# Reordering two dense sums, two quarters' dot products and two one-hot chunks in a fused attention and expert-lookup kernel

**Profile.** The page is one execution under the profiler, slowest core; times in us unless marked ns, Lnnn a source line. Parts: engine busy times, 40 slices in busy tenths (PEclk is TensorE's granted clock), DMA queues, the critical chain, the costliest instruction groups (busy, mean ns, idle before and its releaser), DMA issues.

```text
span 1101.8 us, 20965 instructions
## 1 busy us (share of the span) xinstructions
PE 933.4 (85%) x6426; PEld 718.2 (65%) x6426; DVE 892.6 (81%) x4728; ACT 555.9 (50%) x1434; POOL 783.1 (71%) x787
## 2 busy tenths in 40 slices
PE   8886657799988699998689997789997879998898
PEld 5443345568775568784568775568786557876798
DVE  2785959879888969888959888969987977977886
ACT  2113335457365547455446545546645546735684
POOL 1177777777777778776778777777777777777750
PEclk9898759699988889998879997969997969999999
DMA  2033335378755369764368774349774338876596
GB/s 96 18 108 108 103 105 156 101 255 291 237 182 158 104 226 300 236 205 151 104 193 304 240 228 148 108 139 311 260 251 147 104 101 281 283 235 215 169 354 216
DMA packets 98690, 207.46 MB, mean 188 GB/s; under 512 B 19473, under 2 KB 24338, under 8 KB 98578
## 3 DMA queue, kind: packets, MB, share of 16 engines
q0 software_dynamic: 36864, 100.71, 30.7%
q1 hardware_dynamic: 61138, 105.15, 28.0%
q10 hardware_dynamic: 576, 0.26, 0.1%
HBM read 204.87 MB, written 1.18 MB: 187 GB/s over the span
## 4 chain that ended last, share of the span: by engine, by line
PE 48%; DVE 28%; ACT 8%; issue 7%; POOL 4%; DMA 4%; SPq 1%; DVEq 0%; ACTq 0%
PE X L1085 16%; PE ACC L1033 10%; PE A L1059 7%; DVE gd L784 4%; POOL rows L425 4%; PE X L1074 4%; DVE stage L773 4%; DVE top_i L707 4%; DMA stage<-in_down_t 4%; ACT rows L474 3%; PE A L1166 3%; DVE stage L772 3%; DVE top L704 3%; DVE rows L678 2%; PE B L1147 2%
## 5 line engine op out<-in xcount | busy, mean ns | idle before, releaser
L425 POOL DMA_INDIRECT rows<-in_table,idx x768 | 777.9, 1013 | 274.9 <-issue 230.6
L474 ACT ACTIVATE rows<-rows,vals 128x128 f32<-128x128 f32 x768 | 234.1, 393 | 11.4 <-DVE vals L686 11.4
L1074 PE MATMUL X<-q2Td,stage 128*128 128x128 f32 x1536 | 197.1, 284 | 28.1 <-ACT stage L493 17.3
L1074 PEld LDWEIGHTS X<-q2Td,stage 128*128 128x128 f32 x1536 | 184.7, 195 | 40.1 <-issue 22.9
L1059 PE MATMUL A<-stage 64*128 64x128 f32 x1344 | 120.4, 337 | 79.0 <-issue 60.8
L678 DVE CUSTOM_DVE_ANT_0 rows<-rows,qin 128x128 f32<-128x128 f32 x768 | 167.4, 287 | 24.3 <-DMA rows<-in_table,idx 24.3
L1085 PEld LDWEIGHTS X<-stage,gd 128*128 128x128 f32 x1536 | 174.8, 192 | 4.9 <-issue 4.8
L1033 PE MATMUL ACC<-rows,ident 128*128 128x512 f32 x352 | 177.6, 647 | 0.0
L1085 PE MATMUL X<-stage,gd 128*128 128x128 f32 x1536 | 177.0, 275 | 0.0
L483 ACT COPY gd<-A 128x512 f32<-128x512 f32 x168 | 89.4, 592 | 162.8 <-PE A L1059 162.0
L1059 PEld LDWEIGHTS A<-stage 64*128 64x128 f32 x1344 | 106.3, 237 | 97.7 <-issue 75.9
(11 more groups left out here) (151 smaller groups left out, 844.9 us busy)
## 6 DMA issues: line engine op xcount, KB each, us to landing
stage<-in_down_t SPq DMA_DIRECT2D x192, 256.0 KB, 4.9
stage<-in_up_t SPq DMA_DIRECT2D x192, 256.0 KB, 3.9
rows<-in_table,idx POOLq DMA_INDIRECT x768
h<-in_txt SPq DMA_DIRECT2D x16, 64.0 KB, 4.4
gd<-in_patches SPq DMA_DIRECT2D x1, 768.0 KB
out<-res SPq DMA_DIRECT2D x10, 64.0 KB
gd<-in_wq_ffn SPq DMA_DIRECT2D x1, 512.0 KB, 6.5
gd<-in_keys SPq DMA_DIRECT2D x1, 512.0 KB, 7.0
```

The source lines that it names most:

```text
L425: nc.gpsimd.indirect_dma_start(rows[:, k, :], None, table, bass.IndirectOffsetOnAxis(ap=idx[:, j, k:k + 1], axis=0)).then_inc(s_rows[c], 16)
L474: ins = nc.scalar.activation(up, up, ACT.Copy, scale=vals[:, k:k + 1])
L1074: last = mm(X[:, s % 2, n * P:(n + 1) * P], w[:, n, :], q2Td[:], start=True, stop=True)
```

**Starting point.**

| what | value |
|---|---|
| median of three runs | 1098.57 us (1097.96 to 1100.51) |
| the profiled execution: its own time, its span | 1103.59 us, 1101.8 us |
| busy, share of the span | PE 85%, DVE 81%, POOL 71%, ACT 50% |
| L425 gathers, POOL | 768, 1013 ns each; idle before them 274.9 us, 230.6 of it issue |
| L678 dots, DVE | 768, 287 ns each; idle before them 24.3 us, for rows |
| L772, L773 one-hots, DVE | 384 each, 296 and 360 ns |
| L1085 dense sums, PE | 1536, 275 ns each |
| group 2: L1085 at 455.87 us, five slices | 4.63 us |
| group 2: L846 mask on DVE | 491.39 us, lasts 1.22 us |
| group 2: the onT copy L539 on ACT | 503.95 us, lasts 0.28 us |
| granted clock of TensorE, 456 to 486 us and 486 to 514 us | 1.00 and 0.76 |

**Reference program.**

```python
h = concatenate([tok(x, W, b), txt], axis=1)
h = h + attn(layernorm(h))            # weights 1 + s + s*s/2, causal
q_tok = layernorm(h)
qh = q_tok @ Wq.T + bq
sub_scores = einsum('nhcf,hcef->nhce', qh, keys)
s, idx = top_k(sub_scores, 8)         # two half searches per head
best_s, best_pos = top_k(all sums of the two halves, 8)
indices = all_idx[best_pos]           # 64 rows per token
v = gelu(einsum('nd,nhkd->nhk', q_tok, w_down[indices])) * softmax(best_s)
h = h + einsum('nhk,nhkd->nd', v, w_up[indices])
```

**Modification.** In the dense step, place 2 (ahead of the search's transpose) gets three slices of dense sums instead of five, and place 4 (behind the scores) nine instead of seven. The VectorE step has a new place for one-hots between the mask's `factors` and the attention output; the old places 1 and 2 become 2 and 3. The first gathered step's one-hots go 2, 2, 1, 3 instead of 2, 3, 3 to these places; the second's stay where they were. With `both`, in the first gathered step, the dots of its second quarter (the next tile's first) stand right behind those of its first, ahead of one-hots and mask.

```diff
-        HOTS = [[2, 3, 3, 0, 2, 2, 0, 0], [3, 1, 0, 0, 0, 0, 0, 0]]
+        HOTS = [[2, 2, 1, 3, 2, 2, 0, 0], [3, 0, 1, 0, 0, 0, 0, 0]]
-        SUM = [5, 4, 5, 0, 7, 0, 2, 9]
+        SUM = [5, 4, 3, 0, 9, 0, 2, 9]
...
                 if three[0]:
                     dots(*three[0])
+                if both:
+                    dots(*three[1])
                 if before is not None:
                     softmax(f - 1, wts[:, before, :])
                 hots(0)
...
                 if three[0]:
                     factors(*three[0])
+                hots(1)
                 weighs(0)
-                if three[1]:
+                if three[1] and not both:
                     dots(*three[1])
...
                 norms(1)
-                hots(1)
+                hots(2)
                 weighs(1)
...
-                hots(2)
+                hots(3)
                 weighs(2)
...
                      ahead=f + 1,
+                     both=j == 0,
```

More of the change, by code:

```diff
@@ L830, in step @@
             def step(f, t, three, patch=None, dense=None, hots=nothing, weighs=nothing, ahead=None,
-                     before=None, at_start=None, at_middle=None, norms=nothing):
+                     before=None, at_start=None, at_middle=None, norms=nothing, both=False):
                 src = h0[:, f % H0_BUF, :]
@@ L936, in gathered_step @@
                      weighs=spread(weigh, i, WEIGHED) if j else nothing,
-                     ahead=f + 1,
+                     ahead=f + 1, both=j == 0,
                      at_start=(lambda: result_dense(i - 1)) if j == 0 and i > 0 else None,
```

**Forecast.** VectorE, TensorE and GpSimd's gathers were taken to run nearly level in the middle groups. Terms of 2.5 + 0.2 + 0.9 + 0.8 = 4.4 us later at the end went with a forecast of 1102.5 us, between 1095.5 and 1108.

**After the run.** Change in run time: +1.1%.

| kernel | median, us | its runs | ratio to before, 95% interval |
|---|---|---|---|
| before | 1099.51 | 1097.96 to 1100.51 | |
| changed | 1111.32 | 1108.83 to 1115.01 | 1.0111 [1.0075, 1.0147] |

The change makes the kernel 1.1% slower, 11.8 us by the medians. The profiled executions span 1101.8 and 1111.4 us, 9.6 us apart; that of before, with 1103.6 us, was slower than its median, so this difference is the smaller one.

A forecast was written before the change was run, and what follows sets the result against it.

The forecast's parts named there:

- Two dense sums behind the scores: Dense step: search starts 1.8 us earlier, but TensorE's work before the transposes stays and the softmax waits for ScalarE; counted 0.
- The moved dots wait for rows, so that one-hots start 3.8 us later: First gathered step, VectorE: with about 1.1 us of landing, dots end near 491.3; one-hots and mask start 3.8 us later.
- Ready one-hots give 3.3 us back: First gathered step: TensorE's 2.70 us wait behind the attention output goes; 3.3 us return before ScalarE has copied the transposed output.
- About 0.2 us left per group: First gathered step: what remains per group of the later one-hots against the 3.3 us that come back.
- GpSimd stops about 2.5 us in each of groups 1 to 4: Landing to first-quarter sum takes 2.5 us longer than GpSimd's next 16 gathers; stops before were 0, 2.34, 1.57, 1.70 us.
- Group 0's delay of some 6 us is taken up by slack: Group 0: the change delays its own step by some 6 us, which slack against the gathers should take up.
- way to the faster side: Rows land before the dots need them: 1.1 us paid against 3 us won per group, 1093 us; chance of faster 0.22.

**Why the prediction was wrong.**

The forecast was 1102.5 us, 3.9 above the 1098.6 us known for the kernel before, with 1108 as the upper end; measured were 1111.3 us, 11.8 above 1099.5. The main cause is the dots of the second quarter, moved ahead of one-hots and mask in the first gathered step. With the dots alone put back the kernel took 1087.5 us (ratio 0.9921), and with nothing but the dots moved 1124.3 us (1.0249). The forecast had this loss in kind, but charged 4.4 us for it. Two of its steps failed: GpSimd's stops were put at 2.5 us in each of groups 1 to 4 and measured 3.02 to 5.51 us, and group 0's delay was put at nothing, while 7.5 us of it were still there when the same stage of group 1 began.

**Two dense sums behind the scores: counted 0, right.** Alone they gave a ratio of 0.9998 [0.998, 1.0016]. The longest wait of the search shrinks by 1.8 us, from 3.6 to 1.8, and the longest of the softmax after it for ScalarE grows from 1.6 to 3.2.

**The moved dots wait for rows, so that one-hots start 3.8 us later: right in kind, uneven in size.** Before, VectorE waited for rows in group 0 only; after, 8.21, 1.51, 3.60, 2.08 and 5.91 us in groups 0 to 4. One-hots start 2.7, 4.7, 3.3 and 7.1 us in groups 1 to 4 after ScalarE has written their numbers (in group 2 at 499.33 against 494.60 us), and 19.0 us in group 0. One term was too small: the landing of a gather was put at 1.1 us behind the end of its GpSimd instruction, and the chain of waits shows 2.68 us from its start, about 1.7 us from its end.

**Ready one-hots give 3.3 us back: right in size.** From the first one-hot to ScalarE's copy of the transposed output the group-2 step took 16.5 us before (487.48 to 503.95) and 13.4 us after (499.33 to 512.70). In groups 1 to 4 that is 3.1, 3.1, 2.5 and 4.3 us. With the dots put back, the one-hots' new place and the neutral sums together are worth 0.8%.

**About 0.2 us left per group: mis-sized.** The forecast's own figures, 3.8 less 3.3, leave 0.5 us. The stage from the dense step's last transposes to the transpose ahead of the next scores changed by -0.8, +2.3, +0.6 and +3.9 us in groups 1 to 4, 6.0 us in all. In group 2 the sum is 4.7 us of late one-hots, less 3.1 us won, plus 0.7 us because the sum after the projection takes 6.06 instead of 5.33 us, which was taken as unchanged. TensorE had been idle 3.31 us ahead of the projection, and the granted clock over that sum was 0.59 instead of 0.67: it ran more of the time at the lower of its two levels, 1.2 GHz. Over the whole stage the clock was not lower (0.76 against 0.74), so it explains this term and not the loss. With rows ready, 1.1 us of lateness went with a stage clock of 0.79 instead of 0.92, and 16 matmuls took 2.08 us at a granted clock of 0.51 instead of 1.16 us at 1.00. The Trainium skill, "TensorE: Matmul & The Clock Gate", section "Part 1: The HAM clock gate", has the clock gate pass all pulses or half of them by how busy the array has recently been; 1.8 times the duration at half the clock agrees.

**GpSimd stops about 2.5 us in each of groups 1 to 4: right in kind, too small.** It stops 3.02, 3.96, 4.06 and 5.51 us, 16.6 us against 5.6 before, where the forecast had 10.0, that is 4.4 more. The loop was seen rightly (landed rows, dots, one-hots, scaling, sum, next gathers). By the trace it lasts 21.8 to 22.9 us from landing to GpSimd's next gather (in group 2, 497.60 to 520.49), and GpSimd has gathers for only 16.4 to 18.9 us of it. The forecast took the difference as 2.5 us in every group; it is 3.0 to 5.5 us, most in group 4.

**Group 0's delay of some 6 us is taken up by slack: failed.** Its stage grew by 8.2 us, GpSimd stopped 4.55 us there, where no stop was forecast, and group 1's stage starts 7.5 us later than before (322.98 against 315.50 us). Putting the dots back in group 0 alone wins only part of it: the kernel still took 1106.8 us (1.0090 against 1.0111), because in the next group VectorE, early now, waited 7.96 instead of 1.51 us for rows. What group 0 costs at the end is not resolved: the medians differ by 4.6 us, the ratios by some 2 us with overlapping intervals.

**What the forecast did not have: the order costs even when rows are ready.** With four of 64 gathers left out per tile, so that the wait for rows is gone but for 0.86 us, moving the dots ahead in groups 1 to 4 still cost 13.5 us (1088.1 against 1074.7), where it cost 19.3 us with all gathers (1106.8 against 1087.5). The forecast's way to the faster side, rows landing in time and 1093 us, did not come about, as rows came late in every group. Its arithmetic held where rows were ready: one-hots 1.0 to 2.1 us late, and the stage 0.4 to 2.0 us shorter than in the kernel before in groups 1 to 4. But the kernel with the dots behind the mask is faster still. How the loss splits stays in part open: inside the stage late rows are the larger part (10.6 of 18.4 us), the place ahead of one-hots and mask, with TensorE's lower clock, the rest (7.8 us); by the kernels' times late rows are the smaller part (5.8 of 19.3 us).

The forecast judged the moves only together, as a loss and a gain that nearly cancel. One by one they are +2.5% for the dots alone and -0.8% for the rest alone; together they are +1.1%, as the dots cost less, 1.9%, beside the one-hots' new place.

**What to carry to other kernels.**

An idle stretch at the head of a step (2.27 us here) is no room for work that is longer than it (3.4 us of dots), and still less for work whose input may come later than the stretch ends: in an engine that works in order, everything behind it waits too, and if the late work frees the buffer of the engine that feeds it, one wait per round becomes two. Keep such work behind the instructions that other engines wait for, where its own wait is at least in part hidden, and look in the trace for when its input lands and not only for when it was used. When a change joins moves, cost each alone: a good one can hide in a bad sum.

**What the runs showed of the hardware.**

- A gather of 128 rows of 1 KB occupies GpSimd 0.95 us (1.01 on average over all 768) and comes every 1.25 us; from its start to landed rows the chain shows 2.68 us.
- Leaving out 44 of 768 gathers, 55 us at that pace, made the kernel with the dots behind the mask only 12.8 us faster: so GpSimd was one of several queues of nearly the same length; it then stops up to 8.83 us for sums.
- The same 16 one-hot matmuls took 1.16 us at a granted clock of 1.00 and 2.08 us at 0.50 or 0.51. One idle stretch ahead of them does not tell which: behind waits of about 1.5 and 0.6 us the second chunk took 2.08 us in the kernel before and 1.16 us in the one with 44 gathers left out.
- The sum of a quarter took 3.60 us at a granted clock of 1.00, 4.97 at 0.72, 5.33 at 0.67, 5.92 at 0.61, 6.06 at 0.59 and 6.14 at 0.58: duration times clock is 3.6 us each time. The DMA share (0.61 to 0.92) made no difference to that: at a share of 0.18 it took 5.25 us at 0.68.
